# Feed-forward in a macaron layer: low halves of transposed operands subtracted by GpSimd instead of TensorE

**Profiler page.** How to read it: one execution, slowest core, us unless ns; L and a number is a source line. 1 busy time by engine, 2 the same in 40 slices (tenths; PEclk the granted TensorE clock), 3 DMA queues, 4 the chain that set the end, 5 groups by cost and what they waited for, 6 DMA issues and landing times. The chain is left out here.

```text
span 3663.0 us, 88206 instructions
## 1 busy us (share of the span) xinstructions
PE 3414.6 (93%) x29924; PEld 3091.3 (84%) x29924; DVE 2948.6 (80%) x4756; ACT 2269.6 (62%) x4086; POOL 828.1 (23%) x834
## 2 busy tenths in 40 slices
PE   0799996999999999999999999999999999599998
PEld 0799995788888888888888888888888888499998
DVE  7899994787887787887878878887878878599996
ACT  1355542677777677767767767776777767255454
POOL 2223322121212221122211212212122111133322
PEclk9999998999999999999999999999999999799999
DMA  6211113454554454464545545545544543211111
GB/s 201 79 57 56 52 43 94 111 124 109 134 126 94 116 142 109 105 149 103 121 105 139 120 105 128 121 103 140 121 100 115 132 99 85 98 50 52 52 52 35
DMA packets 157962, 373.48 MB, mean 102 GB/s; under 512 B 19216, under 2 KB 61072, under 8 KB 157200
## 3 DMA queue, kind: packets, MB, share of 16 engines
q1 hardware_dynamic: 157712, 370.30, 39.6%
HBM read 129.31 MB, written 39.58 MB: 46 GB/s over the span
## 5 line engine op out<-in xcount | busy, mean ns | idle before, releaser
L1321 DVE SCALAR_TENSOR_TENSOR at_eT_lo<-at_t_ps,at_eT_hi 128x512 f16<-128x512 f32 (+3 forms) x1536 | 852.8, 555 | 360.3 <-ACT at_eT_hi L1236 336.9
L1236 ACT ACTIVATE at_eT_hi<-at_t_ps 128x512 f16<-128x512 f32 (+3 forms) x1536 | 755.6, 492 | 319.0 <-PE at_t_ps L1147 294.3
L1229 ACT ACTIVATE at_e_rows<-at_s_ps,at_neg_max 128x1024 f32<-128x1024 f32 (+7 forms) x1024 | 761.8, 744 | 179.1 <-DVE at_neg_max L1315 160.4
L1147 PE MATMUL at_t_ps<-at_ident,at_e_rows 128*128 128x128 f32 x4608 | 803.1, 284 | 0.0
L1315 DVE TENSOR_REDUCE at_neg_max<-at_s_ps 128x1 f32<-128x1024 f32 (+7 forms) x1024 | 766.3, 748 | 22.5 <-PE at_s_ps L1137 20.1
L1133 PE MATMUL at_s_ps<-at_kh_st,at_q_st 128*128 128x512 f32 (+2 forms) x1536 | 587.2, 382 | 34.3 <-issue 22.0
L1163 PE MATMUL at_o_ps<-at_v_cols,at_eT_hi 128*128 128x132 f16 x4608 | 613.2, 222 | 2.1 <-DVE at_eT_lo L1321 1.6
L1163 PE MATMUL at_o_ps<-at_v_cols,at_eT_lo 128*128 128x66 f16 x4608 | 568.8, 193 | 0.0
L1134 PE MATMUL at_s_ps<-at_kl_st,at_q_st 128*128 128x512 f32 (+2 forms) x1536 | 516.2, 343 | 0.0
L1147 PEld LDWEIGHTS at_t_ps<-at_ident,at_e_rows 128*128 128x128 f32 x4608 | 493.2, 141 | 0.1
L1163 PEld LDWEIGHTS at_o_ps<-at_v_cols,at_eT_hi 128*128 128x128 f16 x4608 | 434.4, 98 | 26.0 <-issue 16.5
(11 more groups left out here) (185 smaller groups left out, 7088.0 us busy)
## 6 DMA issues: line engine op xcount, KB each, us to landing
at_kh_st<-at_k_hi SPq DMA_DIRECT2D x256, 256.0 KB, 4.5
at_kl_st<-at_k_lo SPq DMA_DIRECT2D x256, 256.0 KB, 5.9
at_w_qk<-w_qk_split SPq DMA_DIRECT2D x65, 512.0 KB, 6.2
at_q_st<-at_q_hi SPq DMA_DIRECT2D x128, 256.0 KB, 3.9
at_q_st<-at_q_lo SPq DMA_DIRECT2D x128, 256.0 KB, 4.9
at_w_v<-w_v_split SPq DMA_DIRECT2D x66, 256.0 KB, 5.7
at_w_out<-w_out_split SPq DMA_DIRECT2D x32, 512.0 KB, 3.8
ffn_x_rows<-in_L_attn_query_dram SPq DMA_DIRECT2D x32, 256.0 KB, 2.9
```

The costliest lines, as they stand in the source:

```text
L1147: last = nc.tensor.transpose(t_ps[i % TBUF][:, b * P:(b + 1) * P], e_rows[:, n % 4, (k0 + b) * P:(k0 + b + 1) * P], ident[:])
L1229: nc.scalar.activation(e_rows[:, n % 4, :w], s_ps[n % 2][:, col:col + w], ACT.Exp, bias=neg_max[:, n % 4:n % 4 + 1]).then_inc(sem("exp_don ...
L1236: nc.scalar.activation(eT[0][:, i % EBUF, :count * P], t_ps[i % TBUF][:, :count * P], ACT.Copy, scale=PSCALE).then_inc(sem("eT_hi"), 1)
L1321: nc.vector.scalar_tensor_tensor(out=eT[1][:, i % EBUF, :count * P], in0=t_ps[i % TBUF][:, :count * P], scalar=PSCALE, in1=eT[0][:, i % EB ...
```

**Old kernel.**

| | us |
|---|---|
| median of 3 runs | 3662.7 (3660.74 to 3663.0) |
| profiled execution, its own time | 3664.81 |
| profiled execution, span | 3663.0 |
| TensorE (PE) busy | 3414.6 (93%) |
| VectorE (DVE) busy | 2948.6 (80%) |
| ScalarE (ACT) busy | 2269.6 (62%) |
| GpSimd (POOL) busy | 828.1 (23%) |

**Reference program.**

```python
def fp4_quant_dequant(x):                       # blocks of 16 along the last dim
    xb = x.reshape(shape[:-1] + (shape[-1] // 16, 16))
    scale = jnp.maximum(jnp.max(jnp.abs(xb), axis=-1, keepdims=True) / 6.0, 1e-12)
    xn = xb / scale
    idx = jnp.searchsorted(_MID, jnp.abs(xn))   # nearest of 0 .5 1 1.5 2 3 4 6
    return (_GRID[idx] * jnp.sign(xn) * scale).reshape(shape)

def fp4_linear(x, w):
    return jnp.einsum('bsk,nk->bsn', fp4_quant_dequant(x), fp4_quant_dequant(w))

def ffn(x, w_gate, w_up, w_down):               # x: (8, 1024, 256), inner width 704
    h = silu(fp4_linear(x, w_gate)) * fp4_linear(x, w_up)
    return fp4_linear(h, w_down)

x = x + 0.5 * ffn(layernorm(x), w_gate, w_up, w_down)
x = x + attention(layernorm(x), Wq, Wk, Wv, Wo, span_val)   # 16 heads of 64, causal, masked span
x = x + 0.5 * ffn(layernorm(x), w_gate, w_up, w_down)
```

**Change tried.** The products with minus identity are gone. ScalarE copies each transposed tile out of PSUM twice, once rounded (`hi`) and once raw (`x_raw`, `h_raw` in SBUF), and GpSimd subtracts `hi` from the raw copy to make `lo`. PSUM is free for the next transpose after the raw copy. GpSimd's body gets three subtractions of 512, 768 and 768 columns per macro, and its other work is set around them. In VectorE's body the codes move ahead of the normalisation of rows, the block maxima ahead of the residual, and the statistics of rows behind the units.

```diff
--- before.py
+++ after.py
@@ -216,7 +216,8 @@
         xT = [sb(f"xT_{part}", [P, 2, KT, W2 // KT], F32R) for part in ("hi", "lo")]
         hT = [sb(f"hT_{part}", [P, 2, IT, P], F32R) for part in ("hi", "lo")]
         ident = sb("ident", [P, P])
-        minus = sb("minus", [P, P], F32R)
+        x_raw = sb("x_raw", [P, W2])
+        h_raw = sb("h_raw", [P, 2, IPAD])
         gu_ps = ctx.enter_context(nc.psum_tensor(f"{tag}_gu_ps", [P, 4, 512], F32))
         xT_ps = ctx.enter_context(nc.psum_tensor(f"{tag}_xT_ps", [P, 512], F32))
         hT_ps = ctx.enter_context(nc.psum_tensor(f"{tag}_hT_ps", [P, 1024], F32))
@@ -378,20 +379,20 @@
             def body(i, k, r):
                 if has(i):
                     inner(i, 0)
+                if has_set(i - 1):
+                    to_codes(i - 1)
                 if has(i + 3):
                     row_norm(i + 3, (k + 3) % UNROLL)
-                if has_set(i - 1):
-                    to_codes(i - 1)
                 if has(i):
                     inner(i, 1)
+                if has_set(i):
+                    block_max(i)
                 if has(i - 3):
                     residual(i - 3, (k + 1) % UNROLL, r - 1 + (k + 1) // UNROLL)
                 if has_set(i):
-                    block_max(i)
+                    to_units(i, k % 2)
                 if has(i + 4):
                     row_stats(i + 4, k, r + 1)
-                if has_set(i):
-                    to_units(i, k % 2)
 
             over_macros(dve, body)
 
@@ -417,6 +418,21 @@
                 nc.gpsimd.tensor_tensor(blocks_of(x_q[:]), blocks_of(code[:, XCOL:]), per_block(scale[:, par, XCOL // QB:], 2 * XB),
                                         ALU.mult).then_inc(sem("x_q"), 1)
 
+            def rest_rows(m, par):
+                pool.wait_ge(sem("x_raw"), m + 1)
+                if has(m - 2):
+                    pool.wait_ge(sem("up_done"), 2 * m - 2)
+                nc.gpsimd.tensor_tensor(xT[1][:, par].rearrange("p k n -> p (k n)"), x_raw[:],
+                                        xT[0][:, par].rearrange("p k n -> p (k n)").bitcast(F32), ALU.subtract).then_inc(sem("xT_lo"), 1)
+
+            def rest_inner(m, j):
+                t = 2 * m + j
+                pool.wait_ge(sem("h_raw"), t + 1)
+                if has(m - 1):
+                    pool.wait_ge(sem("down_done"), t - 1)
+                nc.gpsimd.tensor_tensor(hT[1][:, j].rearrange("p k n -> p (k n)"), h_raw[:, j],
+                                        hT[0][:, j].rearrange("p k n -> p (k n)").bitcast(F32), ALU.subtract).then_inc(sem("hT_lo"), 1)
+
             def scale_inner(m, j, par):
                 pool.wait_ge(sem("code"), m + AHEAD_X + 1)
                 pool.wait_ge(sem("scale"), m + AHEAD_X + 1)
@@ -426,11 +442,18 @@
                                         per_block(scale[:, par, j * HB:(j + 1) * HB], HB), ALU.mult).then_inc(sem("h_q"), 1)
 
             def body(i, k, r):
+                if has(i + 1):
+                    rest_rows(i + 1, (k + 1) % 2)
+                if has(i - 2):
+                    rest_inner(i - 2, 0)
                 if has(i - 1):
-                    for j in range(2):
-                        scale_inner(i - 1, j, (k + 1) % 2)
+                    scale_inner(i - 1, 0, (k + 1) % 2)
                 if has(i + 2):
                     scale_rows(i + 2, (k + 1) % 2)
+                if has(i - 2):
+                    rest_inner(i - 2, 1)
+                if has(i - 1):
+                    scale_inner(i - 1, 1, (k + 1) % 2)
                 if has(i + 4):
                     root(i + 4, k % 2)
 
@@ -438,27 +461,30 @@
 
         @block.scalar
         def _(act):
-            act.wait_ge(sem("ident"), 1)
-            nc.scalar.activation(minus[:], ident[:], ACT.Copy, scale=-1.0).then_inc(sem("minus"), 1)
-
             def coarsen(i):
 
                 a, b = set_cols(i)
                 act.wait_ge(sem("unit"), i + AHEAD_X + 1)
                 nc.scalar.activation(coarse[:, a:b], unit[:, a:b], ACT.Abs, scale=2.0 ** 22).then_inc(sem("coarse"), 1)
 
-            def out_rows(m, part, par):
-                act.wait_ge(sem(("x_turned", "x_rest")[part]), m + 1)
-                if has(m - 2) and part == 0:
+            def out_rows(m, par):
+                act.wait_ge(sem("x_turned"), m + 1)
+                if has(m - 2):
                     act.wait_ge(sem("up_done"), 2 * m - 2)
-                nc.scalar.activation(xT[part][:, par].rearrange("p k n -> p (k n)"), xT_ps[:], ACT.Copy).then_inc(sem(("xT_hi", "xT_lo")[part]), 1)
-
-            def out_inner(m, j, part):
+                nc.scalar.activation(xT[0][:, par].rearrange("p k n -> p (k n)"), xT_ps[:], ACT.Copy).then_inc(sem("xT_hi"), 1)
+                if has(m - 1):
+                    act.wait_ge(sem("xT_lo"), m)
+                nc.scalar.activation(x_raw[:], xT_ps[:], ACT.Copy).then_inc(sem("x_raw"), 1)
+
+            def out_inner(m, j):
                 t = 2 * m + j
-                act.wait_ge(sem(("h_turned", "h_rest")[part]), t + 1)
-                if has(m - 1) and part == 0:
+                act.wait_ge(sem("h_turned"), t + 1)
+                if has(m - 1):
                     act.wait_ge(sem("down_done"), t - 1)
-                nc.scalar.activation(hT[part][:, j].rearrange("p k n -> p (k n)"), hT_ps[:, :IPAD], ACT.Copy).then_inc(sem(("hT_hi", "hT_lo")[part]), 1)
+                nc.scalar.activation(hT[0][:, j].rearrange("p k n -> p (k n)"), hT_ps[:, :IPAD], ACT.Copy).then_inc(sem("hT_hi"), 1)
+                if has(m - 1):
+                    act.wait_ge(sem("hT_lo"), t - 1)
+                nc.scalar.activation(h_raw[:, j], hT_ps[:, :IPAD], ACT.Copy).then_inc(sem("h_raw"), 1)
 
             def silu_of(m, j):
                 act.wait_ge(sem("gate_done"), 2 * m + j + 1)
@@ -470,18 +496,13 @@
                 if has_set(i - 1):
                     coarsen(i - 1)
                 if has(i + 1):
-                    out_rows(i + 1, 0, (k + 1) % 2)
+                    out_rows(i + 1, (k + 1) % 2)
                 if has(i - 2):
-                    out_inner(i - 2, 0, 0)
-                if has(i + 1):
-                    out_rows(i + 1, 1, (k + 1) % 2)
-                if has(i - 2):
-                    out_inner(i - 2, 0, 1)
+                    out_inner(i - 2, 0)
                 if has(i + 1):
                     silu_of(i + 1, 0)
                 if has(i - 2):
-                    out_inner(i - 2, 1, 0)
-                    out_inner(i - 2, 1, 1)
+                    out_inner(i - 2, 1)
                 if has(i + 1):
                     silu_of(i + 1, 1)
 
@@ -489,39 +510,26 @@
 
         @block.tensor
         def _(pe):
-            def turn(out, data, first, last):
-
-                return nc.tensor.matmul(out, data, ident[:], start=first, stop=last, is_transpose=True, skip_group_check=True)
+            def turn(out, data):
+
+                return nc.tensor.transpose(out, data, ident[:])
 
             def turn_rows(m):
 
                 pe.wait_ge(sem("x_q"), m + 1)
                 if has(m - 1):
-                    pe.wait_ge(sem("xT_lo"), m)
+                    pe.wait_ge(sem("x_raw"), m)
                 for n, (kt, j) in enumerate((kt, j) for kt in range(KT) for j in range(2)):
-                    last = turn(xT_ps[:, n * P:(n + 1) * P], x_q[:, j * HID + kt * P:j * HID + (kt + 1) * P], n == 0, False)
+                    last = turn(xT_ps[:, n * P:(n + 1) * P], x_q[:, j * HID + kt * P:j * HID + (kt + 1) * P])
                 last.then_inc(sem("x_turned"), 1)
-
-            def rest_rows(m, par):
-
-                pe.wait_ge(sem("xT_hi"), m + 1)
-                nc.tensor.matmul(xT_ps[:], minus[:], xT[0][:, par].rearrange("p k n -> p (k n)"), start=False, stop=True,
-                                 skip_group_check=True).then_inc(sem("x_rest"), 1)
 
             def turn_inner(m, j, par):
                 pe.wait_ge(sem("h_q"), 2 * m + j + 1)
                 if j or has(m - 1):
-                    pe.wait_ge(sem("hT_lo"), 2 * m + j)
+                    pe.wait_ge(sem("h_raw"), 2 * m + j)
                 for kt in range(IT):
-                    last = turn(hT_ps[:, kt * P:(kt + 1) * P], h_q[:, par, j, kt * P:(kt + 1) * P], kt % 4 == 0, False)
+                    last = turn(hT_ps[:, kt * P:(kt + 1) * P], h_q[:, par, j, kt * P:(kt + 1) * P])
                 last.then_inc(sem("h_turned"), 1)
-
-            def rest_inner(m, j):
-                pe.wait_ge(sem("hT_hi"), 2 * m + j + 1)
-                for a, b in ((0, 4), (4, IT)):
-                    last = nc.tensor.matmul(hT_ps[:, a * P:b * P], minus[:], hT[0][:, j, a:b].rearrange("p k n -> p (k n)"),
-                                            start=False, stop=True, skip_group_check=True)
-                last.then_inc(sem("h_rest"), 1)
 
             def product(m, j, par, half):
                 passes = [(kt, a, b) for kt in range(KT) for a, b in ((0, 0), (0, 1), (1, 0))]
@@ -561,10 +569,6 @@
```

(8 more changed lines are left out.)

**Estimate beforehand.** TensorE was taken to bound the feed-forward passes at 14.71 us per macro, then VectorE at 14.0 after the change. 0.7 us x about 60 macros gave 41 us less than 3662.7: 3622 us, range 3606 to 3646.

**Outcome.** The kernel now needs 5.4% more time.

The changed kernel takes 3861.29 us (median of 4 runs, 3860.64 to 3862.22), the kernel before 3662.85 us (4 runs): a ratio of 1.0539, 95% interval 1.0525 to 1.0553. The range of the prediction was 3606 to 3646 us; the change is a clear loss.

What follows compares the result with a forecast made beforehand.

Steps and rivals of the forecast that it cites:

- TensorE sets the pace before, and is relieved: Both feed-forward passes: TensorE never pauses at 14.71 us per macro; removing the products with minus identity takes 0.97 us off.
- the longer way of the low half of x: Low half due after 4 us of products; two copies and a subtraction take about 2.3 us, so it stays off the chain.
- the 13.74 us that the prediction left it: Feed-forward passes: TensorE's estimated need per macro once the products with minus identity are gone.
- VectorE needs 14.0 us per macro in the new order: Feed-forward passes: VectorE becomes the bound, with 13.70 us busy per macro plus 0.3 us of waits.
- VectorE's pauses: VectorE's 1.01 us of pauses per macro: the new order removes part, leaving an estimated 0.3 us of waits on its own results.
- 0.7: Forecast gain in us per macro, over about 60 macros in steady state, for 41 us less in all.
- GpSimd gets 4.2 us and has room, so nothing is lost: GpSimd, busy 4.6 us per macro, gets 2,048 more columns, 4.2 us, making 8.8 in all, with room.
- stretch VectorE's wide passes: Slower case: GpSimd's added 4.2 us stretch VectorE's passes beside them by 30%: 15.2 us per macro, 3695 us; chance of slower 0.04.
- untouched: Attention between the two feed-forward passes: the change was taken to leave it as it was.

**Why the prediction was wrong.**

**The main cause.** In this kernel GpSimd's subtractions and several of VectorE's passes do not run at the same time: the one that is issued later waits until the other instruction has ended. VectorE, which sets the pace once TensorE is relieved, lost 3.86 us per macro in this way (codes 2159 to 3040 ns, two normalisations 408 to 1696 ns each, `tied` 216 to 616 ns), and a macro went from 14.71 to 18.03 us. With the subtractions cut to 16 and 24 columns and all else kept, the codes were back at 2176 ns and the kernel took 3731 instead of 3861 us. With fills of zeros, which read nothing, behind those few columns, the codes stayed at 2159 ns.

**TensorE sets the pace before, and is relieved: right.** Its busy time fell to 166.62 of 200 us, and in its place VectorE became the bound, busy 194.28 of 200; between 250 and 500 us TensorE waited 43.6 us for VectorE's product for h, and for nothing else, so the longer way of the low half of x over ScalarE and GpSimd did stay off the chain. Per macro, though, no run shows the 13.74 us that the prediction left it: its records, whose ends are modelled, add up to 166.62 / 200 x 18.03 = 15.0 us at a mean clock of 0.95, and to 239.59 / 250 x 14.64 = 14.0 us at a clock of 1.00 in the kernel with few columns subtracted and VectorE's old order.

**VectorE needs 14.0 us per macro in the new order: about right, for its work alone.** With only the new order in the kernel before, a macro took 15.24 us, of which 1.07 were normalisations waiting for GpSimd's scaling: 14.17 us without them. With the subtractions cut to few columns the same sum gives 14.20. VectorE's pauses were under-sized: with the new order alone it was idle 250 - 241.01 = 9.0 us, or 0.55 us per macro, where 0.3 had been allowed. So about 0.5 us per macro were there to be gained and not 0.7 (of which 60 macros make 42 us, not the 41 written). The account closes: 14.17 + 3.86 = 18.03 us, the macro as measured, or 18.06 from 14.20.

**GpSimd gets 4.2 us and has room, so nothing is lost: the step that failed.** GpSimd was to be busy 8.8 us per macro; it was busy 138.42 / 200 x 18.03 = 12.5 us, waiting included. The prediction saw that the added work might stretch VectorE's wide passes, put 3695 us on it and held it unlikely, because no stretch was seen where the two overlapped. None of the rows put down for it shows the two at work at once, and the overlaps that the trace has were no evidence. Before, GpSimd waited for the codes in long pauses, up to 9.1 us at a time and 153.6 us between 250 and 500 us, and began only when VectorE had made the codes; its scalings were done (at 207.26 us in one macro) before VectorE's next pass over two SBUF tensors, the product for `unit` (at 209.38). The waits of the kernel before (us in total, times, longest):

```profile
POOL ffn_h_q L425 <- DVE ffn_code L366: 153.6, 17, 9.1
```

What its scalings overlapped with were the product for h and the residual, which have one input in PSUM, the maxima and the statistics, which have one input: 2144 ns for the maxima before, 2153 after, with GpSimd beside them in both. The change placed work into the pause. It also moved the normalisation from a time in which GpSimd waited to the time in which it starts on the codes.

The Trainium skill says this outright: in "SBUF — State Buffer", section "Who interferes with whom", VectorE and GpSimd share one pair of ports as an exclusive lock for the whole instruction; a VectorE pass with two SBUF inputs contends with a GpSimd instruction that reads SBUF, one in a two-port mode (which a plain scaling of one SBUF tensor can take) with any, and a reduction never. The traces agree: the codes went to 3040 ns beside subtractions and stayed at 2159 beside fills, the normalisations waited for fills too (3.08 us a pair), the maxima stayed at 2153. The same page, section "SBUF: two separate sides", names which one waits: whichever starts second. The timeline agrees, as the subtraction for h issued during the codes took 3.75 us, and beside the maxima 1.84. That the normalisation runs in a two-port mode is inferred from its waiting for fills; no run shows the mode itself.

The size was mis-set too: a stretch of 30% of the 4.2 us was priced, 1.2 us. In fact the wait is no share of the overlap. A pass of 0.37 us waits for what is left of the whole instruction that it meets, and after it the next GpSimd instruction takes its turn: the pair of normalisations went from 0.74 to 3.31 us, the first waiting for a subtraction and the second for a scaling.

**Could the order have saved it?** Not the old one: with only VectorE's order put back the kernel took 3834.8 us, as the waits moved to the statistics and the scales (`var_eps` from 169 to 1119 ns on two columns). Cutting the subtractions into pieces of 128 columns shortened each wait (normalisation 541 ns) but gave 3820.6 us, as GpSimd, busy 242.97 of 250 us, fell behind: even unheld, 16 pieces of 0.42 us make an estimated 6.7 us per macro against 4.9 for the whole subtractions. And with both the columns and the order taken back the kernel took 3674.8 us, 1.0023 of the kernel before: almost undisturbed, VectorE in that order needed 14.64 us per macro, a gain of 0.07 over the kernel before.

**What stays open.** 13.1 us of the loss lie in attention, whose text is the same and which the prediction took as untouched. TensorE waits there before the products for the output, with nothing in the profile that it waits for (the waits of the changed kernel, 700 to 3100 us: us in total, times, longest):

```profile
PE at_o_ps L1165 <- issue: 9.0, 5, 2.0
```

In the kernel with the new VectorE order alone, and in the kernel before, that line does not occur and attention takes 2520.0 and 2523.9 us from the last residual to the last sum; in all six kernels with the changed TensorE program it takes 2537 to 2546. Waits of the same kind before the scores grew by 2.5 us (22.0 to 24.5), so 11.5 of the 13.1 us are placed. Each of the five waits (from 1355.7, 1669.6, 1982.4, 2295.6 and 2609.2 us) has packets of the DMA queues that the profile calls `instruction` in it and within 1 us before it. That points to the loading of a program, and the change makes TensorE's shorter; but such packets come in the kernel before too, and no run tried it, so the cause is not shown. A placement of the subtractions beside the maxima and the statistics alone, where the runs show no waiting (1.84 us for 768 columns), was not tried either.

**What to carry to other kernels.**

Before work goes to an engine that looks idle, ask what the others do in its pauses: here GpSimd's idle time beside VectorE passes over two SBUF inputs, or beside plain scalings of one SBUF tensor, was not free, and its overlap with passes that read PSUM, with maxima and with statistics proved nothing about them. The conflict showed in the profile as longer instructions and a busier engine (VectorE 186.33 to 194.28 of 200 us), not as idle time with a releaser, so compare the duration of each group with its size. Price it by whole instructions: here a short pass waited for what was left of the long one it met.

**What was not expected of the hardware.**

With VectorE's order put back, a pass over two columns went from 169 to 1119 ns in the mean as it met a subtraction of 768 columns. Turns at the end of each instruction held back GpSimd in the same way: a piece of x of 128 columns took 1139 ns in the mean, against 0.42 us from one unheld piece of h to the next. The turns do not always alternate: beside the fills one normalisation waited for two fills in a row (315.62 to 317.31 us). And a phase whose own text is unchanged became 13 us longer when TensorE's program ahead of it was altered.
